# Centring a layer norm's input on ScalarE, and scaling and adding it in one VectorE operation

**Profile.** The page is one execution under the profiler, slowest core; times in us unless marked ns, Lnnn a source line. Parts: engine busy times, 40 slices in busy tenths (PEclk is TensorE's granted clock), DMA queues, the critical chain, the costliest instruction groups (busy, mean ns, idle before and its releaser), DMA issues.

```text
span 293.5 us, 4894 instructions
## 1 busy us (share of the span) xinstructions
PE 279.1 (95%) x1531; PEld 235.1 (80%) x1531; DVE 238.7 (81%) x716; ACT 177.5 (60%) x291; POOL 110.7 (38%) x119
## 2 busy tenths in 40 slices
PE   7899789999999999999999999999999999999990
PEld 3598678888888888888888888888888888778990
DVE  3977898869997798869898798878898678768845
ACT  2688255583477645592576645593565734686980
POOL 4434363325413473324613463325713434203601
PEclk9999999999999999999999999999999999999997
DMA  6569200101101020010201020010200020000101
GB/s 169 194 257 355 76 0 3 36 1 41 32 0 36 0 71 0 4 32 15 56 0 36 0 71 0 0 36 0 71 0 0 0 71 1 2 0 0 39 0 40
DMA packets 14908, 12.83 MB, mean 44 GB/s; under 512 B 912, under 2 KB 13200, under 8 KB 14896
## 3 DMA queue, kind: packets, MB, share of 16 engines
q1 hardware_dynamic: 13648, 9.46, 10.3%
q0 software_dynamic: 864, 2.88, 2.9%
q10 hardware_dynamic: 384, 0.33, 0.6%
HBM read 10.57 MB, written 2.10 MB: 43 GB/s over the span
## 4 chain that ended last, share of the span: by engine, by line
PE 76%; ACT 11%; DVE 7%; issue 2%; DMA 2%; POOL 0%; SPq 0%; DVEq 0%; POOLq 0%
PE bank L411 23%; PE bank L412 23%; PE bank L384 9%; PE bank L394 5%; PE bank L366 3%; ACT L604 3%; PE bank L357 3%; PE bank L370 2%; ACT gelu_t L660 2%; DMA att<-in_att_w 2%; ACT qk_t L604 1%; ACT h_hi L662 1%; PE bank L474 1%; ACT z_t L668 1%; PE bank L402 1%
## 5 line engine op out<-in xcount | busy, mean ns | idle before, releaser
L660 ACT ACTIVATE gelu_t<-bank,vec 128x512 f32<-128x512 f32 (+1 forms) x72 | 47.2, 655 | 49.6 <-PE bank L412 49.0
L411 PE MATMUL bank<-h_hi,ffn_hi 128*128 128x512 f32 (+1 forms) x180 | 66.0, 375 | 0.0
L412 PE MATMUL bank<-h_lo,ffn_hi 128*128 128x512 f32 (+1 forms) x180 | 64.6, 367 | 0.0
L411 PE MATMUL bank<-g_hi,ffn_hi 128*128 128x512 f32 (+1 forms) x144 | 51.5, 367 | 0.0
L412 PE MATMUL bank<-g_lo,ffn_hi 128*128 128x512 f32 (+1 forms) x144 | 51.3, 366 | 0.0
L1083 POOL TENSOR_TENSOR rstd_x<-arg_x,minus_half 128x4 f32<-128x4 f32 (+1 forms) x17 | 22.1, 1303 | 49.3 <-DVE arg_x L756 43.0
L652 ACT ACTIVATE silu_h<-bank,vec 128x512 f32<-128x512 f32 (+1 forms) x36 | 23.0, 642 | 29.2 <-PE bank L412 29.1
L411 PEld LDWEIGHTS bank<-h_hi,ffn_hi 128*128 128x128 f32 x180 | 34.0, 189 | 6.2 <-issue 1.5
L412 PEld LDWEIGHTS bank<-h_lo,ffn_hi 128*128 128x128 f32 x180 | 34.0, 189 | 4.7
L1113 POOL TENSOR_SCALAR h_hi<-silu_h 128x512 fp32r<-128x512 f32 (+1 forms) x36 | 26.4, 735 | 24.3 <-DVE silu_h L892 24.3
L912 DVE TENSOR_TENSOR h_lo<-gelu_t,h_hi 128x512 fp32r<-128x512 f32 (+1 forms) x36 | 25.9, 733 | 11.7 <-ACT h_hi L662 11.6
(11 more groups left out here) (123 smaller groups left out, 546.9 us busy)
## 6 DMA issues: line engine op xcount, KB each, us to landing
ffn<-in_ffn_w SPq DMA_DIRECT2D x5, 512.0 KB, 5.6
ffn_hi<-in_ffn_w POOLq DMA_DIRECT2D x5, 512.0 KB, 5.4
x_res<-in_x SPq DMA_DIRECT2D x8, 256.0 KB, 2.9
x_in<-in_x SPq DMA_DIRECT2D x7, 256.0 KB, 2.6
out_x<-y_out SPq DMA_DIRECT2D x7, 256.0 KB, 2.4
att<-in_att_w SPq DMA_DIRECT2D x1, 320.0 KB, 5.5
ffn<-in_ffn_w SPq DMA_DIRECT2D x1, 256.0 KB, 7.2
ffn_hi<-in_ffn_w POOLq DMA_DIRECT2D x1, 256.0 KB, 8.2
```

The source lines that it names most:

```text
L411: pe.matmul(ps, ffn_hi[:, w], hi, start=start, stop=False)
L412: return pe.matmul(ps, ffn_hi[:, w], lo, start=False, stop=stop)
L660: act.activation(gelu_t[:, m, s], bank[b0 + m][:, s], ACT.Gelu, scale=col(scale + m))
```

**Timings so far.**

| What | Value |
| --- | --- |
| time, median of 3 runs | 295.61 us (295.38 to 295.7) |
| profiled execution: its time, its span | 295.26 us, 293.5 us |
| granted clock of TensorE, mean | 0.993 |
| busy: TensorE | 279.1 us (95%) |
| busy: VectorE | 238.7 us (81%) |
| busy: ScalarE | 177.5 us (60%) |
| busy: GpSimd | 110.7 us (38%) |
| VectorE, y_hat from y_att, 128x128, x32 | 8.9 us, 341 ns each |
| VectorE, x1 from y_hat and x, 128x512, x8 | 5.5 us, 685 ns each |
| GpSimd, root of y's variance, x8 | 10.3 us, 1288 ns each |

**Task.**

```python
def reference(x, ...):
    a = _L0_attn_ref(_layernorm(x), ...)   # gated attention in groups of 32 tokens, plus a linear part; ends in + its own input
    x = x + _layernorm(a)                  # the change acts here: a is y_att in the kernel, the new x is x1
    f = _L0_ffn_ref(_layernorm(x), ...)    # silu(w1)*w2, then h1 + gelu, h2 + gelu, w3 (all without bias, with scales)
    return x + _layernorm(f)

def _layernorm(x, axis=-1, eps=1e-05):
    m = jnp.mean(x, axis=axis, keepdims=True)
    v = jnp.var(x, axis=axis, keepdims=True)
    return (x - m) / jnp.sqrt(v + eps)
```

**Modification.** y_hat is no longer made. VectorE writes the negated mean of y_att right after its statistics. ScalarE makes y_less_mean from y_att with it, one operation for each of the four tiles, without the root that GpSimd takes in the meantime. VectorE then makes x1 with one operation for each tile: y_less_mean times the reciprocal root, plus x. In ScalarE's order the four operations stand in the loop step after the rounding of x_hat and ahead of the gelus of blocks 2 and 3 of the first hidden layer; for chunk 0 they stand ahead of the activations of v of chunk 1.

```diff
--- before.py
+++ after.py
@@ -133,7 +133,8 @@
         same_tile, other_tile = weights[:, :, 0:4:3, :], weights[:, :, 1:3, :]
         gated_t = sb("gated_t", [P, KH, CHUNK])
         y_att = sb("y_att", [P, TILES, DIM])
-        y_hat = sb("y_hat", [P, TILES, DIM])
+        y_less_mean = sb("y_less_mean", [P, TILES, DIM])
+        minus_mean = sb("minus_mean", [P, TILES])
         x1 = sb("x1", [P, TILES, DIM])
         x1_hat = sb("x1_hat", [P, TILES, DIM])
 
@@ -213,8 +214,9 @@
         same_ps, same_set, other_ps, other_set = sem("same_ps"), sem("same_set"), sem("other_ps"), sem("other_set")
         sim_ps, sim_biased, attn_set = sem("sim_ps"), sem("sim_biased"), sem("attn_set")
         mix_ps, gated_set = sem("mix_ps"), sem("gated_set")
-        proj_ps, y_att_set, y_hat_set, x1_set, x1_hat_set = (
-            sem("proj_ps"), sem("y_att_set"), sem("y_hat_set"), sem("x1_set"), sem("x1_hat_set"))
+        proj_ps, y_att_set, minus_mean_set, y_centred, x1_set, x1_hat_set = (
+            sem("proj_ps"), sem("y_att_set"), sem("minus_mean_set"), sem("y_centred"), sem("x1_set"),
+            sem("x1_hat_set"))
 
         x1_kept, x1t_ps, x1t_hi_set, x1t_lo_set = (
             sem("x1_kept"), sem("x1t_ps"), sem("x1t_hi_set"), sem("x1t_lo_set"))
@@ -645,6 +647,13 @@
                 act.wait_ge(x1t_ps, i + 1)
                 act.copy(x1t_hi[:, :], bank[turn1_bank(i)][:, :]).then_inc(x1t_hi_set, 1)
 
+            def centre_y(i):
+                act.wait_ge(minus_mean_set, i + 1)
+                for t in range(TILES):
+                    last = act.activation(y_less_mean[:, t, :], y_att[:, t, :], ACT.Identity,
+                                          bias=minus_mean[:, t:t + 1])
+                last.then_inc(y_centred, 1)
+
             def silu_w1(f, part=WHOLE, blocks=range(KF)):
                 s, tiles, b0 = part
                 for m in blocks:
@@ -703,6 +712,7 @@
             linear_heads(1)
             activations_gate(1, [0])
             sum_ffn_low(4)
+            centre_y(0)
             activations_v(1)
             weigh_other_tile(1)
             activations_gate(1, [1])
@@ -714,6 +724,7 @@
                 gelus(i - 1, h1_ps, C_SH1, g1_hi, g1_hi_set, blocks=range(2))
                 if ahead:
                     round_x_hat(i + 1)
+                centre_y(i)
                 gelus(i - 1, h1_ps, C_SH1, g1_hi, g1_hi_set, blocks=range(2, KF))
                 gelus(i - 1, h2_ps, C_SH2, g2_hi, g2_hi_set, blocks=range(KF - 1))
                 if not ahead:
@@ -860,17 +871,18 @@
                                   ALU.add).then_inc(y_att_set, 1)
                 dve.wait_ge(y_att_set, i + 1)
                 statistics("att", i, of(y_att))
-
-            def y_normalize(i):
+                dve.tensor_scalar(minus_mean[:, :], mv["att"][:, :, 0], -1.0, None, ALU.mult).then_inc(minus_mean_set, 1)
+
+            def add_x(i):
                 dve.wait_ge(rstd_done["att"], i + 1)
-                normalize("att", y_hat, of(y_att), y_hat_set)
-
-            def add_x(i):
-                dve.wait_ge(y_hat_set, i + 1)
+                dve.wait_ge(y_centred, i + 1)
                 dve.wait_ge(res_loaded, 16 * i + 16)
                 if follows_another(i):
                     dve.wait_ge(x1_kept, i)
-                dve.tensor_tensor(flat(x1), flat(y_hat), flat(x_res), ALU.add).then_inc(x1_set, 1)
+                for t in range(TILES):
+                    last = dve.scalar_tensor_tensor(x1[:, t, :], y_less_mean[:, t, :], rstd["att"][:, t:t + 1],
+                                                    x_res[:, t, :], ALU.mult, ALU.add)
+                last.then_inc(x1_set, 1)
 
             def x1_statistics(i):
                 dve.wait_ge(x1_set, i + 1)
@@ -979,7 +991,6 @@
             add_x_norm(0)
             bias_similarities(1)
             square_relu(1)
-            y_normalize(0)
             add_x(0)
             x1_statistics(0)
             weigh_same_tile(1)
@@ -1010,7 +1021,6 @@
                 low_gelu1(f, 1)
                 if ahead:
                     low_x_hat(i + 1)
-                y_normalize(i)
                 low_gelu1(f, 2)
                 add_x(i)
                 low_gelu1(f, 3)
```

**Predicted.** TensorE, 95% busy, was taken to set the end, time moving only at late releases. Six loop steps (1.5 us) plus the last step (1.0 us) made 2.5 us, put at 2.2: 297.8 us, range 296.2 to 299.2.

**Outcome.** The kernel now needs 1.3% more time.

The kernel after takes 299.4 us (299.01 to 300.01, five runs) beside 295.38 us (294.98 to 295.7, five runs): 1.0131 times as long, 95% interval 1.0117 to 1.0146. That is 4.0 us slower, outside the predicted range.

A forecast was written before the change was run, and what follows sets the result against it.

The forecast's parts named there:

- TensorE bounds the kernel and only late releases move the end: Whole kernel: TensorE, 95% busy, sets the end; 512-column matmuls start every 0.23 us; time moves only where releases come too late.
- The sum: Whole kernel: 1.5 us from six loop steps plus 1.0 us from the last step, 2.5 us, put at 2.2.
- the 2.2 us forecast: Whole kernel: predicted slowdown, lowered from 2.5 us because VectorE's savings may give back some.
- the deduction for VectorE's savings: Whole kernel: sum of 2.5 us put at 2.2, since VectorE's savings may give back some.
- each of six loop steps loses 0.1 to 0.4 us, 0.25 likely, waiting for g_lo of block 2: Loop steps: g_lo ends at 153.55 instead of 153.02, matmul follows at 153.7, restarts slowly; 1.5 us in six steps.
- two casts: ScalarE ahead of the third gelu: casts of 396 and 511 ns give 280 ns an operation, 1.0 us for four.
- the last step loses 1.0 us through x1_hat: Last step: g_lo of block 2 0.6 us later, add 0.4 us longer, so x1_hat's chain and TensorE come 1.0 us later.
- The chain: Last step: g_lo of block 2, then the add, then x1_hat, which releases its turning on TensorE; 1.0 us later.
- VectorE's savings lie off the path: VectorE: saves about 0.5 us a chunk, off the path, though the savings may give back some.
- The strongest rival: Loop steps lose nothing, last step's chain gets 0.5 us shorter, giving 295.1 us; no chance of its own, faster 7%.

**Why the prediction had the direction and missed the size.**

**The main cause.** The change costs 4.0 us, 299.4 instead of 295.4 us, for two reasons that the runs separate. The larger is ScalarE's four operations in their place ahead of the gelu of block 2 (the third of the four blocks of hidden features), by which g_hi, g_lo and TensorE's matmul with that block come late in each of the six loop steps, and x1 and x1_hat in the last step: with all buffers kept in their old places the change took 298.34 us, and with ScalarE's operations taken out of that kernel (the mean then isn't subtracted) 295.47 us, so they cost 2.9 us. The smaller is the new 16-byte buffer, which moved the buffers behind it by 32 bytes and with that widened the spacing of the matmuls: with all buffers in their old places the change took 298.34 instead of 299.4 us, 1.1 us less, and the kernel before with nothing but that move took 297.14 instead of 295.36 us, 1.8 us more. The two don't add (2.9 + 1.8 is more than 4.0), as part of what the matmuls save by closer spacing is lost again at the wait for g_lo: with the buffers in their old places the gap ahead of block 2 is 0.09 us longer in each loop step and 0.14 us in the last, 0.7 us in all.

**That TensorE bounds the kernel and only late releases move the end: half right.** The prediction took the spacing of the 512-column matmuls, which it read as 0.23 us, as a given of the kernel. It isn't: 387 distances were 226 or 227 ns before and 20 after, at a granted clock of 1.00 in the loop in both, and rounded to 0.23 us the two can't be told apart. This is the step that failed. The sum had no term for the place of buffers in SBUF, and that term alone carried the median from inside the range (298.34 us, single runs up to 300.22) to outside of it (299.4 us). Of the 1.8 us between the 2.2 us forecast and the 4.0 us measured, it makes about 1.1; the loop steps make 0.5, and the deduction for VectorE's savings 0.3.

**That each of six loop steps loses 0.1 to 0.4 us, 0.25 likely, waiting for g_lo of block 2: right, at its upper part.** With buffers in their old places TensorE's matmul with block 2 came 0.23 us later and its restart cost 0.08 us more (0.31 us to the next matmul instead of 0.23), and the steps were 0.33 us longer, 2.0 us in six where 1.5 had been put down. Four ScalarE operations were estimated at 1.0 us from two casts; they took 1.17 us: each lasts 417 ns (387 the shortest), and starts 0.29 us after the one before. The casts have no bias column, the new operations have one. The Trainium skill, ScalarE: Activation LUTs, in its section What ACT_TABLE_LOAD costs, gives an operation with a bias column 280 ns plus 0.833 ns an element, which is 387 ns for 128, with an overlap of 93 ns between neighbours. The trace agrees with this for the shortest of the 32, 387 ns, and for the 0.29 us from start to start; the median of 417 ns lies above it.

**That the last step loses 1.0 us through x1_hat: right.** It was 1.03 us longer with the buffers in their old places and 1.14 us in the kernel after; TensorE waited 0.5 us for g_lo and 0.4 us for x1_hat there in the kernel after, both named in the trace. The chain went as described: with the buffers in their old places g_lo of block 2 ended 0.7 us later in the step, x1 1.1 us and x1_hat 1.05 us. That x1 has no room was seen again when ScalarE's operations and the making of x1 were put behind the work on blocks 2 and 3, so that x1 ended 2.4 us later than before the change: the kernel took 304.3 us, with x1_hat 1.8 us later in the last step. In each loop step TensorE then waited 1 us for h_lo of the second hidden layer; there x1_hat had also become 1 us longer, beside a GpSimd operation that had become 1 us longer with it, and how much of the wait is this and how much the late x1 no run separates.

**That VectorE's savings lie off the path: right, and they gave nothing back.** VectorE was busy 3.9 us less in the whole kernel, and with its part of the change alone the time was 295.47 beside 295.36 us, ratio 0.9997 [0.998, 1.0014]. In the last step, where they might have counted, g_lo of block 2 then ended 0.5 us earlier, but the adding took 0.4 us longer, so x1 ended when it did before. Taking 0.3 us off the sum for them was an error.

**The strongest rival, ScalarE's operations hidden by overlap and y_hat out of the way of g_lo, 295.1 us: wrong.** VectorE sat idle for 1.60 us ahead of g_lo of block 2, waiting for g_hi, so the 1.11 us that y_hat had taken ahead of it was turned into idle time.

**What stays open.** With the kernel before unchanged but for an unused buffer, moves of 32, 64 and 128 bytes cost 1.4 to 1.8 us and a move by 2,048 bytes nothing, which fits start addresses within some unit; the size of the unit, which of the buffers from h0_hi on it is, and what in the chip makes it so, were not tried. The Trainium skill, SBUF — State Buffer, in its section SBUF: two separate sides, says that among the engines only the port pair shared by VectorE and GpSimd causes contention and that TensorE waits for no one. TensorE's spacing changed between 0.227 and about 0.233 us here with nothing but addresses changed; whether another engine's access is behind that, against this rule, no run here shows.

**What to carry to other kernels.**

On an engine that is busy 95%, look at the distances between its instructions, not at its waits alone: a new buffer should first be put behind all others, or padded so that the rest stays where it was, before the change itself is judged. Read these distances to the nanosecond: 6 or 7 ns on some 370 of them came with a cost of 1.8 us here, and two decimals of a microsecond hide them. Work moved to an engine with 40% idle time is not free if it stands ahead of an operation that releases the bottleneck; read the room of that release in microseconds and hold it against the time of the new work. Here g_hi of block 2 ended 1.80 us ahead of its matmul in the kernel before (151.80 to 153.60). From the end of g_hi over g_lo to the matmul it takes 0.87 us once y_hat is out of the way (154.46 to 155.33 in the kernel after). That leaves 0.93 us for new work of 1.17 us, 0.24 us too little; with the buffers in their old places the matmul came 0.23 us late. Time taken off an engine that only waits afterwards is worth nothing.

**What the runs showed of the hardware.**

At full granted clock the starts of 512-column matmuls lie 226 to 227 ns apart in some stretches and 228 to 237 ns in others (387 and 233 distances in the kernel before, 20 and 597 in the kernel after). How often the lower is reached hangs on buffer addresses: 358 to 406 distances in the five kernels with the buffers in their old places or moved by 2,048 bytes, 15 to 20 in the three with a move by 32 bytes, 81 after one by 64, and 2 after one by 128 bytes. After a wait the distance from the first matmul to the next is 0.31 us. One ScalarE operation on 128 columns with a bias column lasts 417 ns as the median in the kernel after, and four back to back take 1.17 us.
